# Product of probabilities and values with its operands swapped, and the pieces put in another order

## The chip, the cores and the metric

The kernel runs on the 8 cores of one Trainium2 chip, all with the same program and each on its own 16 of the 128 sequences. The metric is device time in microseconds (us) of the slowest core.

## What is computed

The reference runs four blocks over x (128 sequences of 64 tokens, 128 features). Block 0 is a routed mixture of experts with a single-head attention; blocks 1 to 3 are transformer layers with a self-attention, a cross-attention to a context of the same size, and a two-layer perceptron (adaptive layer norms, gates in layers 1 and 2, rotary positions in layer 3). What the change touches is the middle of each of the six attentions, with 16 heads of 8 features:

```python
scores = jnp.einsum('bqhd,bkhd->bhqk', q, k) * scale
w = jax.nn.softmax(scores, axis=-1)
out = jnp.einsum('bhqk,bkhd->bqhd', w, v)
```

All data are 32-bit floats.

## The kernel before, in words

A core's 16 sequences make four groups of four (256 tokens); the groups are numbered 0 to 3 and have buffers of their own. The work of a group is a chain of some 270 pieces: a piece is a few instructions of one engine. A piece's name is a stem, a layer and a part: `mix1s` is the stem `mix` in layer 1's self-attention (`s`; `x` is the cross-attention, `a`, `b`, `m` the three norms of a layer, `2c` the norm of the context for layer 2). All pieces of all groups stand in one hand-made table, `PLACES` (lines 31 to 344), with one number for each group. `Timetable` sorts the pieces by it; every engine then runs its own pieces in that order and waits on semaphores where an operand is not ready. So an engine that meets a piece whose input is late holds up all its later pieces. The costs in `Timetable` (`PE_MM`, `PE_MIX` and so on) only decide which of the eight PSUM banks a product gets.

The six attentions run like this:

- `sa`, `s` (TensorE, L758): scores from tiles of 32 rows by 64 columns, queries stationary; keys masked by head are in `km`, which GpSimd (`kp`, L954) and a DMA (`km`) fill.
- `sub0`, `sub1` (VectorE, L980 and L982): maximum of each head and row, and its subtraction, on half of the heads each; in layer 1's cross-attention also the mask (L976).
- `turn0`, `turn1` (TensorE, L773): eight transposes each, so that the keys lie on partitions.
- `exp0`, `exp1` (ScalarE, L908): exponential from PSUM into `pT`, 128x1024 each.
- `v`, `vb` (TensorE L741, ScalarE L902): values, copied into `vb`, which holds for two sequences at once the values of a head and zeros beside them.
- `mix` (TensorE, L787 and L792): the product. Stationary are 32 columns of `vb`, moving are 64 queries of `pT`; 32 such products give the values times the exponentials, features on partitions. Then 8 products with ones from the constants as stationary and 256 queries moving give the sums of the exponentials, laid out in the same way. All 40 use tiles of 128 rows by 32 columns, four side by side.
- `rec` (ScalarE, L916 and L918): one over the sum, as exp(-ln(sum)), on 128x256.
- `oT` (VectorE, L989): product of the two, which is the transposed attention output, and `p` (TensorE, L707 or L715) the projection from it.

The norms run as `st` (VectorE, L829 and L832), `rstd` (ScalarE, L839 and L841), `ap` (VectorE L850 or GpSimd L858), `nT` (TensorE transposes, L868) and `xn` (ScalarE, L878, L888 or L891). In a layer with gates the projection is followed by `gt` (VectorE, L997), `bk` (two transposes, L722) and `x` (VectorE, L1012).

Block 0 begins with `k0`, `ap0` (GpSimd), `nT0`, `xn0`, and `s0` (TensorE, L1021), and has at the program's start also products of weights with each other (`fold v p0`, `fold v p1`, `fold e p0`, `fold e p1`: L1402), a product for the router (`route p`: L1458) and one for a table (`tab0 p`: L1490). `zero` (GpSimd, L1602 to L1604) clears three buffers of a group.

A matmul of 32-bit floats is two MATMUL records in the trace, each with its weight load (PEld); a transpose is one. So `mix` is 64 records of L787 and 16 of L792.

## Time and profile before

| | |
|---|---|
| median of 3 runs | 356.45 us |
| lowest and highest | 354.12, 356.48 us |
| profiled execution, span of its slowest core (core 2) | 353.9 us |
| spans of the eight cores | 349.5 to 353.9 us |
| mean granted TensorE clock of the cores | 0.990 to 0.998 |

The time of a run is the slowest core's span with what lies around it; the profiled execution has only its span recorded, 2.55 us below the median of the runs and 0.2 us below the fastest of them. Sums that are made against the trace start from 353.9 us, and the same difference is then taken from the median. TensorE has at least one matmul in flight for 88% of the span, VectorE is busy for 73%, ScalarE for 62%, GpSimd for 26%. Matmuls are pipelined, so the busy time of a group of them is a little longer than the time until the next group can start; the chain of waits shows the latter.

### The profile page before, as it was taken

Reading aid. Unit: us, or ns where it says so; the run is one execution under the profiler, and the core shown is the slowest. Engines: PE = TensorE matmul, PEld = TensorE weight load, DVE = VectorE, ACT = ScalarE, POOL = GpSimd, SP = SyncE. Lnnn points to the kernel's source line nnn. Section 1 sums busy time; section 2 is a strip of 40 time slices with the busy share of each in tenths; the row PEclk is TensorE's granted clock in tenths of the full one; section 3 lists DMA queues with packets and bytes.
Section 4 is the critical chain, followed back from the end, with each engine's and each line's share of the span. In section 5 each row is a group of like instructions: output and inputs, shape, how many; then the busy total and the mean of one; then the engine's idle time right before and its main releaser. Section 6 shows DMA issues by size and latency. Waiting matters only on the chain.

```text
span 353.9 us, 10632 instructions; the slowest of 8 cores (349.5 to 353.9 us)
## 1 busy us (share of the span) xinstructions
PE 309.8 (88%) x4352; PEld 236.5 (67%) x4352; DVE 259.1 (73%) x606; ACT 219.1 (62%) x516; POOL 92.2 (26%) x116
## 2 busy tenths in 40 slices
PE   2599999998989998978999999898898777877995
PEld 1388889787756785766866776676675545655784
DVE  2023376878789898995778985869999999998511
ACT  2524464556755658669895666875986354832891
POOL 4721000220463028002356116103204442320110
PEclk9999999999999999999999999999999899998999
DMA  6840250144003000000200000000000000000001
GB/s 138 249 155 0 20 141 0 53 85 141 10 22 110 9 3 3 2 3 9 77 9 18 4 17 2 3 2 9 9 2 10 18 6 13 2 9 2 4 15 45
DMA packets 9823, 12.63 MB, mean 36 GB/s; under 512 B 1688, under 2 KB 7856, under 8 KB 9776
## 3 DMA queue, kind: packets, MB, share of 16 engines
q1 hardware_dynamic: 9776, 11.96, 12.3%
q8 instruction: 35, 0.57, 0.7%
q14 instruction: 12, 0.10, 0.1%
HBM read 9.84 MB, written 0.54 MB: 29 GB/s over the span
## 4 chain that ended last, share of the span: by engine, by line
PE 53%; DVE 26%; ACT 11%; issue 3%; DMA 2%; POOL 2%; SPq 2%; DVEq 0%; POOLq 0%
PE pair L707 10%; PE pair L730 9%; PE pair L773 6%; DVE mx L980 6%; DVE wide L982 6%; PE pair L758 5%; PE pair L787 3%; PE pair L792 3%; ACT wide L908 3%; DMA w0h<-in_hidden_dram 2%; DVE stats L829 2%; PE pair L803 2%; PE pair L807 2%; DVE x L1012 2%; PE pair L868 2%
## 5 line engine op out<-in xcount | busy, mean ns | idle before, releaser
L954 POOL TENSOR_SCALAR km<-kT,konst 128x256 f32<-128x256 f32 x48 | 44.0, 928 | 138.4 <-ACT kT L817 55.2
L908 ACT ACTIVATE wide<-pair 128x1024 f32<-128x1024 f32 x48 | 48.6, 1023 | 30.0 <-PE pair L773 29.7
L773 PE MATMUL pair<-konst,wide 128*128 128x128 f32 x384 | 51.4, 280 | 4.4 <-DVE wide L982 4.1
L773 PEld LDWEIGHTS pair<-konst,wide 128*128 128x128 f32 x384 | 43.4, 143 | 15.4 <-DVE wide L982 7.8
L980 DVE TENSOR_REDUCE mx<-pair 128x16 f32<-128x1024 f32 x40 | 48.6, 1216 | 4.7 <-PE pair L758 4.4
L982 DVE TENSOR_TENSOR wide<-pair,mx 128x1024 f32<-128x1024 f32 x40 | 49.0, 1225 | 1.4
L858 POOL TENSOR_SCALAR wide<-x,mv,rstd 128x128 f32<-128x128 f32 x32 | 25.7, 810 | 73.5 <-ACT rstd L841 73.4
L878 ACT ACTIVATE xn<-pair,table 128x64 f32<-128x64 f32 x112 | 35.8, 406 | 10.5 <-PE pair L868 10.4
L758 PE MATMUL pair<-km,qT 32*64 32x256 f32 x768 | 31.2, 400 | 3.5 <-ACT wide L1364 0.8
L1012 DVE TENSOR_TENSOR x<-pair,x 128x256 f32<-128x256 f32 x40 | 16.8, 420 | 23.5 <-PE pair L803 10.3
L787 PE MATMUL pair<-wide,vb 128*32 128x64 f32 x1536 | 26.4, 220 | 3.4 <-ACT wide L908 2.3
L787 PEld LDWEIGHTS pair<-wide,vb 128*32 128x32 f32 x1536 | 23.1, 110 | 8.3 <-ACT wide L908 3.8
L792 PE MATMUL pair<-wide,konst 128*32 128x256 f32 x384 | 26.3, 380 | 1.1 <-issue 1.1
L829 DVE BATCH_NORM_STATS2 stats<-x 128x6 f32<-128x128 f32 x80 | 19.4, 285 | 9.4 <-DMA x<-in_x_dram 8.3
L868 PE MATMUL pair<-konst,wide 128*128 128x128 f32 x88 | 18.5, 296 | 6.9 <-POOL wide L858 6.2
L730 PE MATMUL pair<-xn,layer 128*128 128x256 f32 x96 | 23.7, 387 | 0.6 <-ACT xn L878 0.5
L707 PE MATMUL pair<-xn,layer 128*128 128x256 f32 x72 | 22.4, 397 | 2.0 <-ACT wide L908 0.8
L839 ACT ACTIVATE rstd<-mv,konst 128x2 f32<-128x2 f32 x44 | 12.9, 294 | 14.6 <-DVE mv L832 14.4
L868 PEld LDWEIGHTS pair<-konst,wide 128*128 128x128 f32 x88 | 10.9, 147 | 16.5 <-POOL wide L858 8.7
L758 PEld LDWEIGHTS pair<-km,qT 32*64 32x64 f32 x768 | 12.9, 131 | 12.8 <-issue 6.3
L902 ACT ACTIVATE vb<-pair 64x256 f32<-64x256 f32 x48 | 18.0, 375 | 5.4 <-PE pair L741 4.7
L850 DVE TENSOR_SCALAR wide<-x,mv,rstd 128x128 f32<-128x128 f32 x48 | 14.6, 353 | 8.4 <-ACT rstd L841 8.3
(145 smaller groups left out, 574.5 us busy)
## 6 DMA issues: line engine op xcount, KB each, us to landing
layer<-in_layer_dram SPq DMA_DIRECT2D x3, 896.0 KB, 7.1
layer<-in_layer_dram SPq DMA_DIRECT2D x3, 512.0 KB, 4.9
km<-kT SPq DMA_DIRECT2D x48, 32.0 KB, 1.8
w0h<-in_hidden_dram SPq DMA_DIRECT2D x3, 450.0 KB, 8.8
wide<-probs_by_expert SPq DMA_DIRECT2D x4, 256.0 KB, 4.1
x<-in_x_dram SPq DMA_DIRECT2D x4, 128.0 KB, 5.1
ctx<-in_ctx_dram SPq DMA_DIRECT2D x4, 128.0 KB, 7.3
wide<-probs_by_expert SPq DMA_DIRECT2D x4, 128.0 KB, 4.1
```

Of the source, the lines that this page charges most:

```text
L707: ins = pe.matmul(b[0:w.shape[-1], 0:T], w, m, start=(i == 0), stop=(i == len(pairs) - 1))
L730: ins = pe.matmul(b[:, n * T:(n + 1) * T], w, m, start=(i == 0), stop=(i == len(pairs) - 1))
L758: ins = pe.matmul(b[64 * b2:64 * b2 + 64, a:a + 256].rearrange("q (j k) -> q j k", j=JH), G.qT[rows, tok:tok + S], G.km[rows, :, tok:tok + ...
L773: ins = pe.transpose(b[:, t:t + 128], G.ss[:, 2 * c + rr, a:a + 128], ident)
L787: pe.matmul(b[32 * m:32 * m + 32, a:a + S], G.vb[:, b2, p, m, odd * PV:odd * PV + 2 * PV], G.pT[:, p, 2 * m + odd, 64 * b2:64 * b2 + 64], ...
L792: ins = pe.matmul(b[32 * m:32 * m + 32, T:2 * T].rearrange("f (p q) -> f p q", p=2), one, G.pT[:, :, 2 * m + odd, :], start=not odd, stop= ...
L868: ins = pe.transpose(b[:, t * 128:(t + 1) * 128], out[:, t, :], ident)
L878: act.activation(dst[:, q * S:(q + 1) * S], tile(name)[:, q * S:(q + 1) * S], ACT.Identity, scale=table[:, scale, seq:seq + 1], bias=table ...
L908: act.activation(G.pT[:, :, 4 * c:4 * c + 4, :].rearrange("k p h q -> k p (h q)"), two_banks(name)[:].rearrange("k (p n) -> k p n", p=2), ...
L954: pool.tensor_scalar(G.km[:, j, :], G.kT[:], konst[:, K_OWN + j:K_OWN + j + 1], None, ALU.mult)\
L980: dve.tensor_reduce(top, heads(s), AX_X, ALU.max).then_inc(*tick("dve", ("max", G.n, tag, c)))
L982: dve.tensor_tensor(heads(ss), heads(s), top.unsqueeze(2).broadcast_to((128, 4 * JH, S)), ALU.subtract)\
```

## The change

- `mix` has its operands swapped. For each of the 8 pairs of heads, each of the two halves of the tokens and each 32 queries, the 32 queries of `pT` are stationary and 18 columns of `vb` are moving: 8 values of one head and a one, 8 values of the other head and a one. That is 64 products on tiles of 128 rows by 32 columns, four side by side as before. The ninth column of a head is its sum of exponentials, so the 8 products with the ones are gone. The first 32 products wait for `exp0` only, the others for `exp1` too.
- The result has queries on partitions. `norm` (VectorE) takes the reciprocal of the 32 sums of each partition and multiplies 128x256 by it; `turn` (TensorE) transposes the result with two transposes; `oT` (ScalarE) copies it out of PSUM. `rec` on ScalarE, with its logarithm and exponential, is gone, and so is the old `oT` on VectorE.
- `vb` is 128x576 instead of 128x768, and `zero` writes the ones into it with two more memsets after a wait for the first ones. The constants lose 48 columns (262 instead of 310).
- `PLACES` is a new table with all pieces in another order, and the costs of `Timetable` are other numbers. In it `mix` is booked with 0.95 us instead of 1.915, a change of TensorE's tile shape with 0.095, and GpSimd's `ap` with 1.55 instead of 0.90.

```diff
 PLACES = {
...
-    "zero": "49 8 141 4",
+    "zero": "43 40 38 83",
...
-    "mix1s": "270 303 393 358",
+    "mix1s": "274 315 409 358",
...
-                self.vb = own("vb", [128, 2, GB // 2, HP // 2, 3 * PV])
+                self.vb = own("vb", [128, 2, GB // 2, HP, PV])
...
-                self.rec = own("rec", [128, T])
+                self.rec = own("rec", [128, TT * NH])
+                self.mixed = own("mixed", [128, TT, D])
...
             for c in range(2):
                 pe.wait_ge(*done("pT", G.n, tag, c))
-            for p in range(2):
-                for b2 in range(2):
-                    for odd in range(2):
-                        for m in range(HP // 2):
-                            a = (2 * p + b2) * S
-                            pe.matmul(b[32 * m:32 * m + 32, a:a + S], G.vb[:, b2, p, m, odd * PV:odd * PV + 2 * PV],
-                                      G.pT[:, p, 2 * m + odd, 64 * b2:64 * b2 + 64], start=not odd, stop=bool(odd))
-            for odd in range(2):
-                one = konst[:, K_ONE + odd * PV:K_ONE + odd * PV + 2 * PV]
-                for m in range(HP // 2):
-                    ins = pe.matmul(b[32 * m:32 * m + 32, T:2 * T].rearrange("f (p q) -> f p q", p=2), one,
-                                    G.pT[:, :, 2 * m + odd, :], start=not odd, stop=bool(odd))
+                for h in range(HP // 2 * c, HP // 2 * (c + 1)):
+                    for p in range(TT):
+                        a = (p * HP + h) * PV
+                        for q in range(0, 128, QT):
+                            ins = pe.matmul(b[q:q + QT, a:a + PV], G.pT[:, p, h, q:q + QT], G.vb[:, q // S, p, h, :], start=True, stop=True)
...
-        def act_mix(act, G, tag):
-
-            name, rec = (G.n, tag, "o"), G.rec[:]
-            act.wait_ge(*done("mm", name))
-            act.activation(rec, tile(name)[:, T:2 * T], ACT.Ln).then_inc(*tick("act", ("ln sum", G.n, tag)))
-            act.wait_ge(*done("ln sum", G.n, tag))
-            act.activation(rec, rec, ACT.Exp, scale=-1.0).then_inc(*tick("act", ("rec", G.n, tag)))
...
         def dve_mix(dve, G, tag):
...
+            heads = tile(name)[:, 0:TT * NH * HV].rearrange("q (h w) -> q h w", w=HV)
+            dve.wait_ge(*done("mm", name))
+            dve.reciprocal(G.rec[:], heads[:, :, HD]).then_inc(*tick("dve", ("rec", G.n, tag)))
             dve.wait_ge(*done("rec", G.n, tag))
-            dve.tensor_tensor(G.oT[:], tile(name)[:, 0:T], G.rec[:], ALU.mult)\
-                .then_inc(*tick("dve", ("free", name), ("oT", G.n, tag)))
+            dve.tensor_tensor(G.mixed[:].rearrange("q t (h d) -> q (t h) d", d=HD), heads[:, :, 0:HD],
+                              G.rec[:].unsqueeze(2).broadcast_to((128, TT * NH, HD)), ALU.mult)\
+                .then_inc(*tick("dve", ("free", name), ("mixed", G.n, tag)))
+
+        def pe_turn_mix(pe, G, tag):
+
+            pe.wait_ge(*done("mixed", G.n, tag))
+            b = claim(pe, (G.n, tag, "oT"))
+            for t in range(TT):
+                ins = pe.transpose(b[:, t * 128:(t + 1) * 128], G.mixed[:, t, :], ident)
+            ins.then_inc(*tick("pe", ("mm", (G.n, tag, "oT"))))
...
+            put(G, "turn" + tag, "pe", 2 * PE_TURN, lambda pe: pe_turn_mix(pe, G, tag), "norm" + tag, takes=[((tag, "oT"), 1)])
+            put(G, "oT" + tag, "act", ACT_256, lambda act: act_out(act, G, (tag, "oT"), G.oT[:], 0.0, ("oT", G.n, tag)), "turn" + tag, gives=[(tag, "oT")])
...
-                pool.memset(G.vb[:], 0.0).then_inc(*tick("pool", ("zeroed", n)))
+                pool.memset(G.vb[:], 0.0).then_inc(*tick("pool", ("blank", n)))
+                pool.wait_ge(*done("blank", n))
+                for e in range(2):
+                    pool.memset(G.vb[:].rearrange("k b p h w -> k (b p h) w")[S * e:S * e + S, :, HV * e + HD:HV * e + HV], 1.0)\
+                        .then_inc(*tick("pool", *([("zeroed", n)] if e else [])))
```

Of the new order three places matter to the prediction. A row below is an engine's instruction: line, operation, the tile written, the tiles read, and its shape; the lines are those of the kernel that the row is of.

TensorE at the program's start, before; L1402 on `w0h` is `fold v`, L868 is `nT0`, L1458 is `route p`, L1021 is `s0`:

```order
L1402 MATMUL pair<-foldT 128x128
L707 MATMUL pair<-cT_all,w0k 128x256 x2
L1402 MATMUL pair<-w0h,foldT 128x450
L868 MATMUL pair<-konst,wide 128x128 x2
L1458 MATMUL pair<-w0h,cond_of_pairs 128x4 x8
L1021 MATMUL pair<-kT,xn 64x64 x4
L1402 MATMUL pair<-w0h,foldT 128x450
L868 MATMUL pair<-konst,wide 128x128 x2
L1490 MATMUL pair<-condT,w0h 128x16 x7
L1402 MATMUL pair<-w0o,foldT 128x128 x2
L1402 MATMUL pair<-cols,w0o 128x3
L1021 MATMUL pair<-kT,xn 64x64 x4
```

The same place now, where L871 is `nT0`, L1027 is `s0`, L1409 on `w0h` is `fold v`, L1068 is `turn0` of block 0 and L1465 is `route p`:

```order
L1409 MATMUL pair<-foldT 128x128
L717 MATMUL pair<-cT_all,w0k 128x256 x2
L871 MATMUL pair<-konst,wide 128x128 x4
L1027 MATMUL pair<-kT,xn 64x64 x8
L1409 MATMUL pair<-w0h,foldT 128x450 x2
L1068 MATMUL pair<-konst,wide 64x128 x4
L1465 MATMUL pair<-w0h,cond_of_pairs 128x4 x8
L1497 MATMUL pair<-condT,w0h 128x16 x7
```

`nT0` and `s0` of two groups have moved ahead of the products with `w0h`, and both halves of `fold v` ahead of `route p`.

TensorE around two `mix` pieces of layer 1, before (L773 is `turn0` or `turn1`, L758 is half of the scores):

```order
L758 MATMUL pair<-km,qT 64x256 x8
L773 MATMUL pair<-konst,wide 128x128 x8
L787 MATMUL pair<-wide,vb 32x64 x32
L792 MATMUL pair<-wide,konst 32x256 x8
L787 MATMUL pair<-wide,vb 32x64 x32
L792 MATMUL pair<-wide,konst 32x256 x8
L773 MATMUL pair<-konst,wide 128x128 x8
```

The first `mix` of layer 1 now (L796), with its `turn` (L995) four rows below and its projection (L717 on `oT`) after three more:

```order
L768 MATMUL pair<-km,qT 64x256 x16
L871 MATMUL pair<-konst,wide 128x128 x2
L796 MATMUL pair<-vb,wide 32x18 x64
L717 MATMUL pair<-cT_all,layer 128x256
L717 MATMUL pair<-xn,layer 128x256
L1497 MATMUL pair<-silT,layer 128x16 x6
L995 MATMUL pair<-konst,mixed 128x128 x2
L717 MATMUL pair<-xn,layer 128x256
L751 MATMUL pair<-layer,xn 64x64 x8
L732 MATMUL pair<-konst,wide 128x128 x2
L717 MATMUL pair<-oT,layer 128x256
```

The two products of `mix` have become one row of 64, and other groups' products stand between `mix` and `turn`, and between `turn` and the projection.

VectorE in layer 3 now; L984 and L986 are `norm`, L974 and L976 the halves of `sub`, L921 to L926 the rotation of keys:

```order
L984 RECIPROCAL rec<-pair 128x32
L986 TENSOR_TENSOR mixed<-pair,rec 128x256
L974 TENSOR_REDUCE mx<-pair 128x16
L976 TENSOR_TENSOR wide<-pair,mx 128x1024
L974 TENSOR_REDUCE mx<-pair 128x16
L976 TENSOR_TENSOR wide<-pair,mx 128x1024
L921 TENSOR_TENSOR kT<-pair,konst 128x256
L922 STREAM_SHUFFLE rot<-pair 128x256
```

In the kernel before, one such place reads as follows (L980 and L982 are the halves of `sub`, L989 is the old `oT`):

```order
L980 TENSOR_REDUCE mx<-pair 128x16
L982 TENSOR_TENSOR wide<-pair,mx 128x1024
L989 TENSOR_TENSOR oT<-pair,rec 128x256
L980 TENSOR_REDUCE mx<-pair 128x16
L982 TENSOR_TENSOR wide<-pair,mx 128x1024
L927 TENSOR_TENSOR qT<-pair,konst 128x256
```

Each attention has one VectorE instruction more, and it stands in the same queue as the long ones of `sub`.

## Rows read from the trace of the kernel before

**Rows 1.** The page: busy time of the engines

```profile
PE 309.8 (88%) x4352; PEld 236.5 (67%) x4352; DVE 259.1 (73%) x606; ACT 219.1 (62%) x516; POOL 92.2 (26%) x116
```

**Rows 2.** Windows: stretch, its length, then busy us of each engine

```profile
0.00:16.00 16.00, 5.11 (x11) 2.68 (x11) 2.81 (x13) 6.83 (x14) 9.12 (x18) 1.00 0.73 189
16.00:30.00 14.00, 14.00 (x66) 12.13 (x67) 3.60 (x16) 3.41 (x10) 4.74 (x7) 1.00 0.42 126
78.00:240.00 162.00, 149.41 (x2508) 111.57 (x2508) 131.78 (x276) 115.67 (x271) 49.36 (x59) 1.00 0.08 26
240.00:335.00 95.00, 79.06 (x1373) 55.97 (x1372) 86.55 (x202) 57.38 (x131) 23.85 (x27) 0.96 0.03 8
```

**Rows 3.** Windows, L787 alone: its records, 64 to a mix

```profile
78.00:240.00 162.00, 16.46 (x960) 14.41 (x960) 1.00 0.08 26
```

**Rows 4.** The page: engines' shares of the chain that ended last

```profile
PE 53%; DVE 26%; ACT 11%; issue 3%; DMA 2%; POOL 2%; SPq 2%; DVEq 0%; POOLq 0%
```

**Rows 5.** The chain in order of time (start, length, what): two mixes of layer 1, back to back

```profile
121.52 1.03 PE pair L787 x64
122.55 0.86 PE pair L792 x16
123.41 0.89 PE pair L787 x64
```

**Rows 6.** The same view, layer 3: the last mix

```profile
331.55 1.10 PE pair L787 x64
332.65 0.86 PE pair L792 x16
```

**Rows 7.** The same view: products with 4 columns moving, and two transposes

```profile
62.71 0.79 PE pair L1092 x8
...
98.90 0.22 PE pair L868 x2
```

**Rows 8.** Windows, weight loads alone, in the first 30 ns of a mix

```profile
110.00:110.03 0.03, 0.02 (x4) 1.00 0.00 0
```

**Rows 9.** Groups by line and shape: busy us, mean ns of one

```profile
L918 ACT ACTIVATE rec<-rec 128x256 f32<-128x256 f32 x24 | 10.0, 417 | 0.8
L989 DVE TENSOR_TENSOR oT<-pair,rec 128x256 f32<-128x256 f32 x24 | 9.9, 418 | 4.5 <-ACT rec L918 4.2
L916 ACT ACTIVATE rec<-pair 128x256 f32<-128x256 f32 x24 | 9.2, 382 | 18.2 <-PE pair L792 18.0
L817 ACT ACTIVATE kT<-pair 128x256 f32<-128x256 f32 x4 | 1.5, 374 | 0.3 <-PE pair L707 0.3
```

**Rows 10.** Single lines: durations min/median/max of small VectorE operations

```profile
L1048 DVE RECIPROCAL mx<-mx x4: 166/166/167, 21.5 to 38.4; 128x2 f32<-128x2 f32 x4
L1046 DVE TENSOR_REDUCE mx<-wide x4: 280/283/286, 21.2 to 38.1; 128x2 f32<-128x128 f32 x4
```

**Rows 11.** Timeline of the start: GpSimd's and TensorE's work before 16 us

```profile
12.05 1.84 PE L1402 MATMUL pair<-w0h,foldT 128*128 128x450 f32 x2 [2.21 <-DMA w0h<-in_hidden_dram]
12.15 1.57 POOL L858 TENSOR_SCALAR wide<-x,mv,rstd 128x128 f32<-128x128 f32 x2 [1.70 <-ACT rstd L841]
```

**Rows 12.** The chain in order of time from 15.99 us on

```profile
15.99 3.55 PE pair L1458 x16
...
20.17 1.80 PE pair L1402 x2
21.97 0.43 PE pair L868 x2
22.39 2.80 PE pair L1490 x14
...
26.45 0.63 PE pair L1021 x8
```

**Rows 13.** Waits of TensorE: in total, times, longest

```profile
PE pair L868 <- POOL wide L858: 6.2, 5, 2.1
```

**Rows 14.** Groups: the longer VectorE operation of `sub`

```profile
L982 DVE TENSOR_TENSOR wide<-pair,mx 128x1024 f32<-128x1024 f32 x40 | 49.0, 1225 | 1.4
```

722 lines of the change are left out of this document (366 added, 356 removed).

## The prediction

> **What bounds the kernel now.** I read the page's engine line first [rows 1]. TensorE has work in flight for 88% of the span, VectorE is busy for 73%, ScalarE for 62%. An average hides where it matters, so the windows come next [rows 2]. The reader is to see four stretches. Until 16 us TensorE works 5.11 us and otherwise waits for weights to land. From 16 to 30 us it never stops. From 78 to 240 us (layers 1 and 2) TensorE is busy for 149.4 of 162 us (92%), VectorE for 131.8 (81%). From 240 to 335 us (the end of layer 2, and layer 3) it is the other way round: VectorE 86.6 of 95 us (91%), TensorE 79.1 (83%). Third, the chain that ended last [rows 4] lies on TensorE for 53% of the span, on VectorE for 26%, on ScalarE for 11%. So TensorE time saved in the third stretch should shorten the run, VectorE time added in the fourth should lengthen it, and ScalarE time hardly counts.
>
> **The mix on TensorE.** A mix is 64 records of L787 and 16 of L792. On the chain it takes 1.03 + 0.86 = 1.89 us; the next one, right behind it and with the same tile shape, takes 0.89 us for its 64 records, so 0.14 us of the 1.03 is the start after another shape [rows 5]. In layer 3 it is 1.10 + 0.86 us [rows 6].
>
> The new mix has 128 records with 18 columns moving instead of 64, four tiles side by side. No row has that shape, so I bound it. In the old form a round of four records takes 4 x 0.89/64 = 55.6 ns. If only the moving columns counted, it would be 55.6 x 18/64 = 15.6 ns, and 32 rounds with the start would be 0.64 us: the lower end. If records can't follow each other faster than the 13.9 ns seen there (0.89/64), 128 of them with the start take 1.92 us: the upper end. Between them lies the weight load, which doesn't shrink with the moving columns. Eight products with 128 stationary and only 4 moving columns take 0.79 us [rows 7], 98.8 ns each, which can only be the load; 32 stationary columns are a quarter of that, 24.7 ns. The four loads of a round can overlap, since four start within the first 30 ns of a mix [rows 8]. That gives 32 x 24.7 ns + 0.14 us = 0.93 us. I take 1.00 us, because each round must also hand over from load to product, which costs some 2 ns a round.
>
> The Trainium skill ("TensorE: Matmul & The Clock Gate", LDWEIGHTS) has the load at its columns divided by 1.2 in ns, 107 ns for 128 columns and 26.7 ns for 32; by that the mix would be 0.99 us, and the trace's 98.8 ns is near it.
>
> Each mix is followed by a new piece `turn` with two transposes, 0.22 us [rows 7]. So TensorE has 1.00 + 0.22 = 1.22 us where it had 1.89: 0.67 us less. With the two ends it is 1.03 us less to 0.25 us more.
>
> 15 of the 24 mixes lie between 78 and 240 us (960 records of L787 [rows 3]; 24 by the count of L989 [rows 9]). TensorE binds there for 92% of the time, so I count nine tenths: 15 x 0.67 x 0.9 = **9.0 us less** (13.9 less to 3.4 more). Of the 9 later ones only two stand on the chain, the last ones [rows 6]: 2 x 0.67 = **1.3 us less** (2.1 less to 0.5 more).
>
> **VectorE.** The old `oT` is 0.42 us; the new multiplication has the same 256 elements and also one operand in PSUM, so it costs the same (strides of 9 elements and a repeated operand are in no row; the broadcast of L982 runs at 1.2 ns an element [rows 14], so I keep 0.42). New is a reciprocal of 32 elements. One of 2 elements takes 0.166 us and a reduction of 128 elements 0.283 us [rows 10]: these are the ends, and I take 0.20, near the first. Between 78 and 240 us it lies in VectorE's free fifth. After 240 us it counts fully: 9 x 0.20 = **1.8 us more** (1.5 to 2.5).
>
> **ScalarE.** It loses 0.382 + 0.417 us and gains a copy of 128x256 like L817's 0.374 [rows 9], 10 us less in all. It is off the path, and I cost it at nothing (1 less to nothing). After a mix the way to the projection was 0.38 + 0.42 + 0.42 = 1.22 us without hand-overs; it becomes 0.20 + 0.42 + 0.22 + 0.37 = 1.21, with one hand-over more and TensorE's and VectorE's queues in it. What covers it is the order: by the rows in the change's section three to four products of other groups stand between `mix` and `turn`.
>
> **The new order at the start.** Before, `nT0` and `s0` of the first groups, the second half of `fold v` and `route p` stood behind products that wait for `w0h`. The first `fold v` starts at 12.05 us, `route p` at 15.99 us, each on the landing of its weights [rows 11, 12], and from there TensorE is never free. Now both halves of `fold v` and both early `nT0` and `s0` stand ahead of `route p`. What leaves the stretch after 15.99 us is 0.63 + 1.80 + 0.43 + 0.63 = 3.49 us [rows 12], where L1021 stands a second time at 19.54 us, and it fits before: 12.05 + 2 x 1.80 = 15.65 us. It needs group 0's `ap0` earlier, which stood on GpSimd at 12.15 us [rows 11] and is now its first piece. The price is that `zero` comes later; three of its pieces now stand behind the two `ap0`, so block 0's copy `pd0` may wait a little. I take **3.0 us less** (3.5 less to nothing).
>
> **The new order elsewhere.** TensorE waits 6.2 us in five places for GpSimd's `ap` [rows 13], which the old table books too short (0.90 against 1.57 us for the two [rows 11]). A better placing can save part of this; no row says how much, and any new order can place something worse. I take **1.5 us less** (6 less to 4 more).
>
> **Sum.** -9.0 - 1.3 + 1.8 - 3.0 - 1.5 = -13.0 us. Against the profiled execution: 353.9 - 13.0 = 340.9 us of span. Its span is 2.55 us below the median of the runs, so the forecast is 356.45 - 13.0 = **343.4 us**.
>
> **The rivals.**
>
> *Records don't follow faster than before* (chance 0.12). For it: 13.9 ns is the shortest mean distance that any row shows. Against it: that distance comes with 64 moving columns, whose passage alone explains it, and four loads start within 30 ns. The mix would take 1.92 us and TensorE 0.25 us more with the `turn`: 15 x 0.25 x 0.9 + 2 x 0.25 = 3.9 more, + 1.8 - 3.0 - 1.5 = +1.2 us, 357.7 us: no change.
>
> *VectorE takes over in layers 1 and 2* (chance 0.10). With 15 reciprocals it has 134.8 us of work there, in a stretch that shrinks from 162 to 153: 88%. `sub` is on the chain there already [rows 4]. If about half of the 9.0 us is lost, the time is 348.4 us, still faster.
>
> *TensorE stops at `turn`* (chance 0.05, slower). `turn` waits for `norm`, and `norm` stands in VectorE's queue among pieces of `sub`, each of two operations of 1.2 us [rows 14]. If the order has too little between `mix` and `turn`, TensorE stands still with all groups' work behind it. From (13.0 + 3.6)/24 = 0.69 us a mix it outweighs everything and costs 1%. With 0.8 us, two thirds of one such operation, it is 24 x 0.8 = 19.2 us, and the time 362.6 us. Against it: the rows of the new order show cover at the first mixes; in layer 3 two halves of `sub` stand right behind a `norm`.
>
> *The weight loads of the four tiles don't overlap* (chance 0.02, slower). Then 128 loads of 24.7 ns are 3.16 us, a mix with its `turn` 3.52 us, 1.63 more than before: 13.5 x 1.63 + 2 x 1.63 = 25.3, + 1.8 - 4.5 = +22.6 us, 379 us. Against it speak 64 records in 0.89 us, which is 13.9 ns for each load and product.
>
> The Trainium skill ("TensorEngine Tiling (Array Packing)", Instruction Overhead) gives every matmul some 60 cycles however few columns move, 25 ns at 2.4 GHz. If this held for the array as a whole, 128 records would take 3.2 us, which is the last rival's time; the trace's 13.9 ns contradicts that. If it holds for each tile, a round is 25 ns, as long as the load, and my sum stands.
>
> **How the numbers follow.** My forecast has 0.71, the rivals 0.12, 0.10, 0.05 and 0.02. About 1% (3.6 us) is what a measurement can tell from no change. Faster by over 1%: 0.71 + 0.10 = 0.81. Within 1%: 0.12. Slower: 0.05 + 0.02 = 0.07. Range: the three cases at 357 us and above hold 0.19, so the range must reach over nearly all of the others. Downwards, the ends of the order (6 instead of 1.5) and of the mix (0.64 us: 4.9 + 0.8 less) would not come together; half of them gives 334 us. Upwards, an order that gains nothing (+1.5), a start that gains 1 us (+2) and the second rival (+5) with a dearer reciprocal (+0.7) give 353, and I go to 354 us.
>
> **What would show it.** In the profile after: 64 new products in about 1.0 us on the chain (1.9 for the first rival, 3.3 for the last), a `turn` of 0.22 us, TensorE's busy time lower by some 14 us, ScalarE's by 10, VectorE's higher by 4 to 5; `route p` still starting at 16 us and `tab0 p` (L1490) starting right behind it, not at 22.39 us [rows 12]; no wait of TensorE on the `norm` above some 5 us in all. Wrong would be: a mix of 1.6 us or more, TensorE waiting for `norm` over 15 us, VectorE busy over 90% already before 240 us, or a `zero` that keeps `pd0` and with it block 0 waiting for several us.

## The result, and the profile after

| | us |
|---|---|
| median of the runs, before | 356.45 (354.12 to 357.23) |
| median of the runs, after | 370.96 (370.45 to 374.27) |
| ratio after / before | 1.045, 95% interval 1.039 to 1.051 |
| forecast | 343.4 (334 to 354) |
| span of the profiled execution after | 369.0 (core 2; the eight cores have 362.9 to 369.0) |

The kernel became 4.5% slower where 3.7% faster was forecast. The miss is 27.6 us. In some executions of these kernels the cores of one die show a lower granted clock and the time is some per cent longer; medians are over all executions, ratios over those without this.

The page of the kernel after: busy time of the engines, the granted clock in 40 slices, and the shares of the chain that ended last. They answer to [rows 1] and [rows 4].

```profile
PE 308.5 (84%) x5552; PEld 250.4 (68%) x5552; DVE 265.5 (72%) x630; ACT 218.2 (59%) x500; POOL 94.6 (26%) x124
...
PEclk9969999989899999899999878998999899997599
...
PE 54%; DVE 17%; ACT 12%; issue 9%; DMA 5%; POOL 2%; SPq 1%; DVEq 0%; POOLq 0%
```

TensorE is busy for as long as before (308.5 after 309.8 us, though its share fell from 88% to 84%), VectorE's share of the chain fell, and yet the span grew by 15 us. What grew is "issue", from 3% to 9% of the chain: time in which an engine waited for nothing that the profile shows.

The same stretches as in [rows 2], after (columns: stretch, length, busy us of PE, PEld, DVE, ACT and POOL, granted clock, DMA share, GB/s):

```profile
0.00:16.00 16.00, 8.65 (x30) 4.64 (x31) 4.84 (x24) 6.22 (x14) 8.20 (x20) 1.00 0.80 182
16.00:30.00 14.00, 14.00 (x74) 12.74 (x73) 2.03 (x8) 6.00 (x17) 6.23 (x13) 0.76 0.45 138
78.00:240.00 162.00, 140.24 (x3084) 111.37 (x3085) 129.91 (x280) 105.50 (x241) 52.32 (x60) 0.94 0.07 21
240.00:335.00 95.00, 73.56 (x1800) 58.86 (x1802) 86.11 (x189) 55.19 (x122) 21.39 (x24) 0.96 0.03 8
```

In the third stretch, where TensorE was busy for 149.4 us, it is now busy for 140.2: it stands idle for 22 of 162 us. VectorE has not taken over (129.9 after 131.8, which is 80%). What was added to this stretch is idle time, not work of an engine. The clock is lower as well: 0.94 after 1.00.

TensorE's waits after (in total, times, longest), which show what it stands idle for:

```profile
PEld pair L796 <- issue: 21.7, 17, 2.6
...
PE pair L796 <- issue: 18.9, 10, 2.5
...
PE pair L871 <- issue: 2.3, 1, 2.3
...
PE pair L871 <- POOL wide L861: 2.1, 3, 0.7
```

L796 is the new product. Its records stop ten times for 18.9 us in all, one more stop stands at L871: 21.2 us. Now the timeline of TensorE, at one mix that stops and at one that doesn't (start, length, what, idle time before it):

```profile
199.53 1.12 PE L796 MATMUL pair<-vb,wide 128*32 128x18 f32 x111
203.00 0.33 PE L796 MATMUL pair<-vb,wide 128*32 128x18 f32 x17 [2.35 <-issue]
...
305.31 1.27 PE L796 MATMUL pair<-vb,wide 128*32 128x18 f32 x128
```

A stop lies in the middle of a mix: 111 of its 128 records run, then nothing for 2.35 us, then the other 17. All its operands were there. The chain in order of time has the same stops on the path (start, length):

```profile
124.27 2.53 issue
...
146.05 2.54 issue
...
200.65 2.35 issue
...
216.70 2.37 issue
...
325.19 2.15 issue
...
335.21 2.47 issue
```

What TensorE waited for is found in a row that is easily passed over, the queue by which the instructions themselves come (page, DMA queues: packets, MB, share of 16 engines):

```profile
q8 instruction: 45, 0.74, 0.9%
```

0.74 MB in 45 transfers are 16 KB each. An instruction has 64 bytes (the Trainium skill, "Perfetto Trace Analysis", The 4-stage abstract model), so one transfer is 256 instructions. Counting TensorE's program gives 11,516: four for a product of 32-bit operands (two weight loads, two matmuls), two for a transpose, one for a wait that stands alone. 11,516/256 is 45.0, so these are TensorE's transfers. The kernel before has 9,117 (35.6 times 256) and 35 transfers.

A new mix is 128 loads and 128 matmuls: 256 instructions, one whole transfer, within 1.1 us. The old one was 160 in 1.9 us.

Then I numbered the stops. These are the stops over 0.7 us inside a mix, by the number of TensorE's load or matmul that came after the stop (`data`), and by its number in the whole program, waits counted (`all`):

```
after, core 0:  data 1124 2868 3612 5582 6334 7070 7569 10051 10555 10806
                all  1212 3004 3772 5820 6588 7356 7868 10428 10940 11196
                mod 256: 188 in all ten
after, core 2:  data 2868 3612 5582 6334 7070 7569 10051 10555 10806; mod 256: 188 in all nine
```

The eight cores stop at ten instructions in all (eight to ten of them in each core; with the stop at L871 nine to eleven, some 20 to 22 us), and each of these is 188 more than a multiple of 256. The transfers' own times in the trace settle what the stops wait for. The eight cores have 81 stops over 0.7 us at such a place, the one at L871 among them, and every one ends 1.2 to 1.6 us after the 16 KB with the next instructions have arrived; at 203.00 us, for instance, TensorE goes on after a transfer from 200.38 to 201.72 us. So TensorE stops at the edge between two transfers and waits for the next one, and no stop over 0.7 us in a mix stands elsewhere.

### The profile page after: what moved, and what is told of

Its sections match the earlier page's. It is cut to its first block, busy times and chain, and to the rows that moved or that the text cites. A ratio compares the mean times of both kernels' runs of the same rounds, so it can differ in the third digit from the quotient of the medians.

```text
span 369.0 us, 13048 instructions; the slowest of 8 cores (362.9 to 369.0 us)
## 1 busy us (share of the span) xinstructions
PE 308.5 (84%) x5552; PEld 250.4 (68%) x5552; DVE 265.5 (72%) x630; ACT 218.2 (59%) x500; POOL 94.6 (26%) x124
## 4 chain that ended last, share of the span: by engine, by line
PE 54%; DVE 17%; ACT 12%; issue 9%; DMA 5%; POOL 2%; SPq 1%; DVEq 0%; POOLq 0%
PE pair L740 10%; PE pair L717 8%; PE pair L783 7%; PE pair L796 6%; PE pair L768 5%; DVE mx L974 4%; ACT wide L911 4%; DVE wide L976 3%; PE pair L871 3%; ACT xn L881 3%; PE pair L810 2%; PE pair L751 2%; PE pair L806 2%; POOL wide L861 2%; PE pair L1497 2%
## 5 line engine op out<-in xcount | busy, mean ns | idle before, releaser
L948 POOL TENSOR_SCALAR km<-kT,konst 128x256 f32<-128x256 f32 x48 | 45.7, 962 | 163.9 <-ACT kT L820 99.4
L783 PE MATMUL pair<-konst,wide 128*128 128x128 f32 x384 | 54.9, 291 | 8.1 <-DVE wide L976 5.5
L783 PEld LDWEIGHTS pair<-konst,wide 128*128 128x128 f32 x384 | 47.0, 150 | 14.8 <-DVE wide L976 8.8
L796 PE MATMUL pair<-vb,wide 128*32 128x18 f32 x3072 | 34.5, 188 | 22.0 <-issue 18.9
L974 DVE TENSOR_REDUCE mx<-pair 128x16 f32<-128x1024 f32 x40 | 48.6, 1215 | 4.5 <-PE pair L768 4.0
L796 PEld LDWEIGHTS pair<-vb,wide 128*32 128x32 f32 x3072 | 31.0, 111 | 29.6 <-issue 21.7
L976 DVE TENSOR_TENSOR wide<-pair,mx 128x1024 f32<-128x1024 f32 x40 | 49.0, 1224 | 1.4
L881 ACT ACTIVATE xn<-pair,table 128x64 f32<-128x64 f32 x112 | 35.8, 410 | 17.1 <-PE pair L871 16.7
L768 PE MATMUL pair<-km,qT 32*64 32x256 f32 x768 | 29.6, 412 | 4.4 <-ACT vb L905 1.8
L842 ACT ACTIVATE rstd<-mv,konst 128x2 f32<-128x2 f32 x44 | 12.9, 293 | 25.6 <-DVE mv L835 25.2
L871 PE MATMUL pair<-konst,wide 128*128 128x128 f32 x88 | 20.3, 322 | 6.0 <-issue 2.3
L717 PE MATMUL pair<-xn,layer 128*128 128x256 f32 x72 | 22.5, 408 | 1.0 <-ACT xn L881 0.8
L984 DVE RECIPROCAL rec<-pair 128x32 f32<-128x32 f32 x24 | 8.4, 349 | 19.9 <-PE pair L796 19.9
L768 PEld LDWEIGHTS pair<-km,qT 32*64 32x64 f32 x768 | 16.1, 137 | 9.5 <-issue 1.9
L740 PEld LDWEIGHTS pair<-xn,layer 128*128 128x128 f32 x96 | 17.7, 195 | 4.0 <-ACT xn L881 1.5
L820 ACT ACTIVATE oT<-pair 128x256 f32<-128x256 f32 x24 | 9.1, 384 | 19.0 <-PE pair L995 18.9
```

The costliest lines, as they stand in the source:

```text
L717: ins = pe.matmul(b[0:w.shape[-1], 0:T], w, m, start=(i == 0), stop=(i == len(pairs) - 1))
L740: ins = pe.matmul(b[:, n * T:(n + 1) * T], w, m, start=(i == 0), stop=(i == len(pairs) - 1))
L768: ins = pe.matmul(b[64 * b2:64 * b2 + 64, a:a + 256].rearrange("q (j k) -> q j k", j=JH), G.qT[rows, tok:tok + S], G.km[rows, :, tok:tok + ...
L783: ins = pe.transpose(b[:, t:t + 128], G.ss[:, 2 * c + rr, a:a + 128], ident)
L796: ins = pe.matmul(b[q:q + QT, a:a + PV], G.pT[:, p, h, q:q + QT], G.vb[:, q // S, p, h, :], start=True, stop=True)
L871: ins = pe.transpose(b[:, t * 128:(t + 1) * 128], out[:, t, :], ident)
```

## The experiments

Times are medians; the kernel before, run beside them, had 355.6, 354.9 and 354.8 us in the three sets (e1 to e4, e5 to e8, e9 to e12). Ratios are to it.

**e1_old_order.** The new product in the order of before. Beside the functions of the new product it has this edit of before:

```diff
-            put(G, "rec" + tag, "act", ACT_256 + ACT_SBUF, lambda act: act_mix(act, G, tag), "mix" + tag, table=EXP_TABLE)
-            put(G, "oT" + tag, "dve", DVE_256, lambda dve: dve_mix(dve, G, tag), "rec" + tag, gives=[(tag, "o")])
+            put(G, "norm" + tag, "dve", DVE_256 + DVE_SMALL, lambda dve: dve_mix(dve, G, tag), "mix" + tag, gives=[(tag, "o")])
+            put(G, "turn" + tag, "pe", 2 * PE_TURN, lambda pe: pe_turn_mix(pe, G, tag), "norm" + tag, takes=[((tag, "oT"), 1)])
+            put(G, "oT" + tag, "act", ACT_256, lambda act: act_out(act, G, (tag, "oT"), G.oT[:], 0.0, ("oT", G.n, tag)), "turn" + tag, gives=[(tag, "oT")])
...
-    "mix1s": "270 303 393 358",
-    "rec1s": "271 309 394 359",
-    "oT1s": "272 310 395 365",
+    "mix1s": "270 304 396 360",
+    "norm1s": "271 305 397 361",
+    "turn1s": "276 314 404 367",
+    "oT1s": "277 315 405 368",
```

> The new product in the order of the kernel before: norm at the old oT's place, turn behind about half of the TensorE pieces that stand between mix and the projection, then oT. Supply theory (TensorE runs out of instructions in a mix: 256 of them in 1.1 us, and each fetch of 16 KB takes some 2.6 us until work goes on): the idle time without a cause (issue) at the mix stays at 15 us or more, and the time lies at 362 to 376 us. Order theory (the product gains, the new order loses): issue at the mix is small and the time lies under 352 us.

Measured: 395.8 us, ratio 1.116 (1.104 to 1.127). TensorE's waits in it (L792 is the mix, L991 the `turn`):

```profile
PE pair L792 <- issue: 16.7, 12, 2.5
...
PE pair L991 <- DVE mixed L982: 5.8, 7, 1.6
PE pair L721 <- ACT oT L816: 5.4, 7, 1.6
```

The stops are here as well, as expected, but the time is 20 us above the 362 to 376 us that were expected with them. The old order adds waits: 5.8 us at `turn`, after 1.6 us in the changed kernel, and 5.4 us of the projection for the copy `oT` (L721), after 0.6. TensorE is also busy for 324.8 us, after 308.5, at a granted clock of 0.921 in this core. How the rest divides was not tried.

**e2_new_order.** The old product in the new order: before with the changed kernel's table alone.

```diff
-    "mix1s": "270 303 393 358",
-    "rec1s": "271 309 394 359",
-    "oT1s": "272 310 395 365",
+    "mix1s": "274 314 405 356",
+    "rec1s": "279 320 406 360",
+    "oT1s": "280 321 407 361",
```

> The old product in the new order: rec and oT take the place of norm. Supply theory: issue waits of TensorE under 5 us in all, TensorE's mean clock back at 0.98 or above, 348 to 360 us. Order theory: the time stays at 366 us or above without any issue waits.

Measured: ratio 1.030 (1.022 to 1.039), from two of its five executions, with 364.7 and 366.5 us; the first is the profiled one. In its mixes the matmuls of L787 wait once for issue:

```profile
PE pair L787 <- issue: 1.0, 1, 1.0
```

So the new order by itself makes hardly any stops, but with the old product, for whose longer mixes it was not made, it costs 3%. The time lies between the two accounts that were set against each other, 348 to 360 us if only the supply counted and 366 us or above if the order did all, and the clock, expected at 0.98 or above, was 0.962 to 0.981. So the new order is no gain by itself. How much of the changed kernel's time is its doing is not known from this run.

**e3_64_queries.** The changed kernel with products of 64 queries in place of 32: half the instructions, the same result.

```diff
-QT = 32
+QT = 64
```

> The changed kernel with 64 instead of 32 queries stationary: 32 products for a mix in place of 64, so half of its instructions, two tiles side by side instead of four. Supply theory: issue at the mix falls from 19 to under 5 us, a mix takes some 1.85 us instead of 1.1 without its stops, and the time falls to 350 to 362 us. Rival (the mix's own length decides): 0.75 us more for each of 24 mixes, 378 us or above.

Measured: 352.7 us (350.4 us in the three executions that the ratio counts), ratio 0.985 (0.977 to 0.993), below both kernels. A mix is now longer (timeline, TensorE) ...

```profile
81.03 2.05 PE L796 MATMUL pair<-vb,wide 128*64 128x18 f32 x64
```

... 2.05 us after 1.27. The pages' rows of this line (busy us, mean ns, idle before) in the changed kernel and here:

```profile
L796 PE MATMUL pair<-vb,wide 128*32 128x18 f32 x3072 | 34.5, 188 | 22.0 <-issue 18.9
...
L796 PE MATMUL pair<-vb,wide 128*64 128x18 f32 x1536 | 49.6, 213 | 2.5 <-ACT wide L911 2.3
```

The mixes keep TensorE busy for 15.1 us more, their stops are gone, and the kernel is 18 to 20 us faster. That alone speaks for the count of instructions and against TensorE's work as the bound.

**e4_split.** The kernel before with each product of 64 columns cut in two of 32: the same work, 128 more instructions to a mix.

```diff
-                    for odd in range(2):
-                        for m in range(HP // 2):
-                            a = (2 * p + b2) * S
-                            pe.matmul(b[32 * m:32 * m + 32, a:a + S], G.vb[:, b2, p, m, odd * PV:odd * PV + 2 * PV],
-                                      G.pT[:, p, 2 * m + odd, 64 * b2:64 * b2 + 64], start=not odd, stop=bool(odd))
+                    for u in range(0, S, 32):
+                        for odd in range(2):
+                            for m in range(HP // 2):
+                                a = (2 * p + b2) * S + u
+                                pe.matmul(b[32 * m:32 * m + 32, a:a + 32], G.vb[:, b2, p, m, odd * PV:odd * PV + 2 * PV],
+                                          G.pT[:, p, 2 * m + odd, 64 * b2 + u:64 * b2 + u + 32], start=not odd, stop=bool(odd))
```

> The kernel before with each of the mix's 32 products of 64 queries split into two of 32 queries: the same columns, 64 more records and 128 more instructions for a mix, the same order. Supply theory: issue waits at the mix grow to 10 us or more in all, and the time rises to 364 to 376 us. Rival (only the array's time counts): a round of four is 31.6 ns instead of 55.6 for half of the columns, 0.15 us more for a mix, at most 360 us.

Measured: 384.0 us, and 378.6 us in the one of four executions whose two dies had the same clock, above the 364 to 376 us expected. Of the profile only cores 4 to 7 are read, with clocks of 0.982 to 0.991: their spans are 369.6 to 375.3 us, some 21 us over before. Core 4's waits (L788 is the cut product, L793 the sums):

```profile
PE pair L788 <- issue: 8.9, 7, 1.9
...
PE pair L793 <- issue: 3.8, 2, 2.0
```

Its stops over 0.7 us too stand 188 past a multiple of 256 (eight in core 0, with those at the sums). So the stops don't need the new product, the new order or the new buffers: the old kernel stops when it has more instructions. How much of the 21 us they are was not separated from the longer mixes. And as the clock of these four cores is 0.98 or above, a low clock is not what makes the stops.

**e5_streams.** The changed kernel with three streams behind its end, 512 products each.

```diff
+STREAMS = (32, 18), (32, 64), (64, 18)
...
+                for n in range(NS):
+                    pe.wait_ge(stored[n], 16)
+                for rows, moving in STREAMS:
+                    for i in range(512):
+                        q, h = i * rows % 128, i // 4 % 8
+                        pe.matmul(pair[0][q:q + rows, h * 64:h * 64 + moving], G0.pT[:, 0, h, q:q + rows], G0.ss[:, 0, 0:moving], start=True, stop=True)
```

> The changed kernel with three streams behind its end, once everything is stored: 512 products each (two records a product), of 32 queries x 18 columns as in its mix, 32 queries x 64 columns as in the old mix, and 64 queries x 18 columns. Unhindered, by the mixes' own records, they take 1024 x 8.5 ns = 8.7 us, 1024 x 16.1 ns = 16.5 us and 1024 x 31 ns = 31.7 us, and need 256 instructions in 1.1, 2.06 and 3.96 us. Theory supply (TensorE runs out of instructions, and a fetch of 256 takes some 2.5 us): the first two streams are held at one fetch per 2.4 to 3.6 us, so 19 to 29 us each and about alike though one needs twice the time of the other unhindered, with 'issue' ahead of their records; the third is not held, 31 to 33 us. Rival (the stops come from the order, the buffers or the banks around the mixes): all three run at the mixes' rate, 8.7, 16.5 and 31.7 us, with no idle time for issue.

Measured: 480.0 us. The timeline of TensorE from the first stream on:

```profile
367.37 2.06 PE L1683 MATMUL pair<-wide 128*32 128x18 f32 x224 [2.61 <-DMA out_dram<-x]
371.57 1.26 PE L1683 MATMUL pair<-wide 128*32 128x18 f32 x128 [2.14 <-issue]
375.58 1.92 PE L1683 MATMUL pair<-wide 128*32 128x18 f32 x128 [2.74 <-issue]
379.03 1.91 PE L1683 MATMUL pair<-wide 128*32 128x18 f32 x128 [1.54 <-issue]
...
401.13 1.99 PE L1683 MATMUL pair<-wide 128*32 128x64 f32 x128 [1.46 <-issue]
404.87 1.99 PE L1683 MATMUL pair<-wide 128*32 128x64 f32 x128 [1.75 <-issue]
408.34 1.99 PE L1683 MATMUL pair<-wide 128*32 128x64 f32 x128 [1.48 <-issue]
...
423.00 54.93 PE L1683 MATMUL pair<-wide 128*32 128x64 f32 x1056 [2.01 <-issue]
```

This is the disputed cost by itself. After the first 224 records (448 instructions were there when it began) the records come in portions of 128, which with their loads are 256 instructions, and the portions start 3.46 us apart (375.58 to 379.03, 404.87 to 408.34), sometimes 3.7 to 4.0. It makes no difference whether 18 or 64 columns move. The last row holds the end of the second stream (32 records) and all of the third, with 64 queries: it needs 54.93 x 256/(2 x 1056) = 6.7 us for 256 instructions and never stops. So the supply is 256 instructions in 3.46 us at best, 13.5 ns each, and the mix wants them at 1.1 us/256 = 4.3 ns each. The transfers' times in core 2 show what the 3.46 us consist of: a transfer starts 1.0 to 1.7 us after TensorE has passed an edge, takes 0.9 to 1.4 us, and TensorE goes on 1.2 to 1.5 us after its end. The first two streams took some 27 and 29 us, where 19 to 29 us each were expected; the third was expected at 31 to 33 us and took 54 us, at the lower clock.

The Trainium skill ("Runtime: NRT & Kernel Launch", Instruction fetch mechanics) has the blocks of 256 instructions, fetched one ahead while the current one runs, and that fits the portions and the edge at 188. It also has the fetch hidden, since instructions are dispatched more slowly than blocks arrive, and room for 2048 of TensorE's. By that the mixes would not stop at all. Here the measurements decide: no more than 448 were ahead, and TensorE stood still for 25.6 us ahead of the streams' matmuls.

The windows over the streams (first, second, and two of the third; busy PE, busy PEld, granted clock) show a second thing, to which I come back:

```profile
367.00:397.00 30.00, 16.11 (x1120) 15.16 (x1121) 0.60 0.02 4
397.00:423.00 26.00, 13.96 (x897) 12.86 (x896) 1.00 0.02 4
423.00:450.00 27.00, 27.00 (x536) 26.91 (x537) 0.52 0.01 3
450.00:478.00 28.00, 27.93 (x524) 27.81 (x522) 0.50 0.01 2
```

**e6_old_order_64.** e1_old_order with 64 queries a product.

```diff
-QT = 32
+QT = 64
```

> The new product in the old order (395.8 us with 32 queries a product) with 64 queries a product, half the instructions. Theory supply: what e1_old_order had of stops for issue (16.7 us on TensorE in its slowest core) goes and each mix grows from 1.1 to 2.0 us, of which 24 x 0.9 lies partly beside other waits: 376 to 388 us, below e1_old_order. Rival (the order alone makes e1_old_order slow, its stops are idle time anyway): the longer mixes come on top, 400 to 415 us. In both it stays above 365 us if the new product needs the new order.

Measured: 385.5 us, ratio 1.084 (1.079 to 1.088), so 10 us below e1_old_order with more work on TensorE (338.7 us busy). The new product does far better in the new order, and in both orders it is faster with fewer instructions.

**e7_two_halves.** The changed kernel with each mix in two pieces of 128 instructions (`pe_mix` makes one half at a call) and other work of TensorE between them where the table could be had so.

```diff
-            put(G, "mix" + tag, "pe", PE_MIX, lambda pe: pe_mix(pe, G, tag), "exp0" + tag, "exp1" + tag, "vb" + tag, takes=[((tag, "o"), 1)], grid=COLUMNS_OF_32)
+            put(G, "lead" + tag, "pe", PE_MIX / 2, lambda pe: pe_mix(pe, G, tag, 0), "exp0" + tag, "vb" + tag, takes=[((tag, "o"), 1)], grid=COLUMNS_OF_32)
+            put(G, "mix" + tag, "pe", PE_MIX / 2, lambda pe: pe_mix(pe, G, tag, 1), "lead" + tag, "exp1" + tag, grid=COLUMNS_OF_32)
...
-    "mix1s": "274 315 409 358",
+    "lead1s": "270 308 407 351",
...
+    "mix1s": "277 317 414 362",
```

> The changed kernel with each mix of 256 instructions cut into two pieces of 128, and the order moved so that other work of TensorE stands between the halves, some 2 us of it in most of the 24 by the planner's numbers; same products, same number of instructions. Theory supply by burst (a fetch of 2.5 us is not covered by what is left in the queue when short products drain it): the idle time for issue on TensorE falls from 21 us to 8 to 15 us, the time to 360 to 369 us, though the order itself is worth some us less. Rival (what counts is the number of instructions of the whole program, or the lower clock, not the burst): idle time for issue stays at 18 to 24 us and the time at 370 to 378 us.

Measured: 354.2 us, ratio 0.999 (0.995 to 1.002): 17 us faster than the changed kernel with the same products and the same 45 transfers, better than expected. Its waits:

```profile
PE pair L804 <- issue: 7.1, 8, 1.9
```

18.9 us have become 7.1. It is the burst that stops TensorE, not the total of instructions. The order was moved too, so the 17 us are not the stops' alone for certain; what that order is worth by itself was not tried.

**e8_64_new_order.** e3_64_queries with the measured costs of the mix and the `norm` in the planner (the model of the engines' queues with which the table is searched), and the table searched again for them.

```diff
-PE_MM, PE_TURN, PE_SCORES, PE_MIX, PE_REGRID = 0.432, 0.1095, 0.96, 0.95, 0.095
+PE_MM, PE_TURN, PE_SCORES, PE_MIX, PE_REGRID = 0.432, 0.1095, 0.96, 1.93, 0.095
...
-            put(G, "norm" + tag, "dve", DVE_256 + DVE_SMALL, lambda dve: dve_mix(dve, G, tag), "mix" + tag, gives=[(tag, "o")])
+            put(G, "norm" + tag, "dve", DVE_256 + 2 * DVE_SMALL, lambda dve: dve_mix(dve, G, tag), "mix" + tag, gives=[(tag, "o")])
```

> 64 queries a product as in e3_64_queries (352.7 us), with the costs of the mix and its normalisation set to what the traces showed (1.93 and 0.66 us in the planner) and the order searched again for them, about 6 us shorter by the planner. Theory: the planner's gain carries over in part, since the stops for issue are few: 345 to 351 us, ratio 0.97 to 0.985. Rival: the order is no longer what holds it (TensorE's own work and the clock are), so no gain: 351 to 356 us.

Measured: 357.2 us, ratio 1.006 (1.003 to 1.009). The expected gain didn't come: the time is above both ranges that were given, and it is slower than e3_64_queries. The planner's 6 us are worth nothing here; why was not followed up.

**e9_shift_168.** The changed kernel with 168 more instructions at TensorE's head and nothing else moved. This tells a stop that belongs to a place in the program's bytes from one that belongs to a mix.

```diff
+                    for i in range(42 if name == "fk" else 0):
+                        q = i % 4 * 32
+                        pe.matmul(b[q:q + 32, 400:418], foldT[:, 1, q:q + 32], foldT[:, 0, 0:18], start=True, stop=True)
```

> The changed kernel with 168 more instructions at TensorE's head (42 products of 32 x 18 into a spare corner of a bank), while it waits for its weights anyway; nothing else moves. In the changed kernel and in e1_old_order and e7_two_halves every stop of over 0.7 us inside a mix stands at an instruction whose number in TensorE's program, waits counted, is 188 more than a multiple of 256, in every core. Theory supply in blocks of 256: the stops again stand at numbers 188 more than a multiple of 256, so at other products than before, for instance at TensorE's data instructions 3698, 9388 and 10139 in place of 2868, 7569 and 10555; with F of 3.8 us from block to block a replay of the trace of core 2 gives 23.8 us of stops in place of 14.7, so some 9 us more: 375 to 384 us. Rival (the stops belong to certain mixes, by what is in front of them or by their buffers): they stay at the same products, and the time stays at 371 +- 2 us.

Measured: 367.8 us, ratio 1.037 (1.033 to 1.042). The stops over 0.7 us in its mixes, in core 2 (the numbering of the changed kernel is 168 less):

```
data 2625 6334 6833 7326 9060 10052 10307; all of them mod 256: 188
in the changed kernel's numbers: 2457 6166 6665 7158 8892 9884 10139
```

None is a product at which core 2 of the changed kernel stopped, and all stand at the edge of a transfer, in all eight cores. So the stops belong to the edges, as expected. The size was wrong: a replay of the trace, with a fixed time from block to block, wanted 9 us more, and the kernel shows 3 us less, which its interval and the changed kernel's (1.039 to 1.051) don't tell from no change. The replay also named stops that didn't come, at 3698 and 9388. The replay let each transfer start when the one before was used up; the trace shows that some start 3 to 5 us later than others, and what delays them stays open.

**e10_halves_shift_64.** e7_two_halves with 64 more instructions at the head.

```diff
+                    for i in range(16 if name == "fk" else 0):
+                        q = i % 4 * 32
+                        pe.matmul(b[q:q + 32, 400:418], foldT[:, 1, q:q + 32], foldT[:, 0, 0:18], start=True, stop=True)
```

> e7_two_halves (354.2 us) with 64 more instructions at TensorE's head, the shift at which the replay of its trace gives the fewest stops (1.6 to 2.6 us in place of 3.7 to 4.4). Theory supply in blocks: 1 to 4 us faster than e7_two_halves, 350 to 353 us, ratio to before 0.985 to 0.995, and idle time for issue at the mix's line below 4 us. Rival: what is left of stops in e7_two_halves costs nothing: 354 us as it was.

Measured: 350.4 us, ratio 0.985 (0.981 to 0.989), faster than e7_two_halves by 3.8 us for instructions that compute nothing that is used. Waits at the mix in its slowest core:

```profile
PE pair L804 <- issue: 4.7, 4, 1.6
```

They are 2.4 us less than in the slowest core of e7_two_halves, and not below the 4 us expected. So the stops explain a part of the 3.8 us; the rest is open.

**e11_reciprocal_twice.** e7_two_halves with the reciprocal computed twice.

```diff
+            dve.reciprocal(G.rec[:], heads[:, :, HD]).then_inc(*tick("dve", ("rec", G.n, tag, 0)))
+            dve.wait_ge(*done("rec", G.n, tag, 0))
```

> e7_two_halves with the reciprocal of the 32 sums computed twice, one after the other, in each of the 24 mixes: 24 x (0.35 us + a wait) = 9 us more of VectorE. It prices the reciprocal, which the prediction had at 0.20 us and 9 of 24 on the path. Theory of the prediction (9 of 24 on the path): 9 x 0.4 = 3.6 us more, 357 to 359 us. Rival (VectorE sets the pace in layers 1 and 2, nearly all of it shows): 8 to 10 us more, 362 to 365 us. Rival (all beside TensorE's work): within 1 us of 354.

Measured: 361.2 us, ratio 1.019 (1.014 to 1.023). Both reciprocals in the groups by line and shape (busy us, mean ns of one, idle before):

```profile
L995 DVE RECIPROCAL rec<-pair 128x32 f32<-128x32 f32 x24 | 8.6, 358 | 0.8
...
L993 DVE RECIPROCAL rec<-pair 128x32 f32<-128x32 f32 x24 | 8.5, 355 | 13.4 <-PE pair L804 13.2
```

The second one is 0.358 us and 0.8/24 = 0.03 us ahead of it, 24 x 0.39 = 9.4 us in all, and 7 us of it show in the time (by the two intervals, 5 to 9), between the two ranges that were given. In this kernel about three quarters of what stands behind a mix on VectorE is on the path: 18 of 24, not the 9 of the prediction.

**e12_64_again.** The kernel of e3_64_queries again, beside the last three, with no edit.

> e3_64_queries once more (it was 0.985 of before, interval 0.977 to 0.993), beside the three above on the same chip, to say which of the versions is the fastest: 349 to 354 us; ratio 0.98 to 0.993.

Measured: 351.5 us, ratio 0.990 (0.986 to 0.993). It is not told from e10_halves_shift_64 (the intervals overlap). Both are 1 to 1.5% faster than the kernel before.

**The stops of all kernels.** The same count for every one: the time that TensorE stood idle for more than 0.15 us at an edge and went on 1.0 to 1.75 us after the end of the next 16 KB transfer, in us, mean of the eight cores of the profiled execution.

| kernel | idle at edges | kernel | idle at edges |
|---|---|---|---|
| before | 1.8 | e6_old_order_64 | 0.0 |
| after | 22.1 | e7_two_halves | 6.2 |
| e1_old_order | 17.0 | e8_64_new_order | 0.0 |
| e2_new_order | 1.9 | e9_shift_168 | 20.4 |
| e3_64_queries | 1.0 | e10_halves_shift_64 | 4.7 |
| e4_split | 16.7 | e11_reciprocal_twice | 5.9 |

The kernels with 256 or more instructions in each uninterrupted mix have 17 to 22 us, those with 160 or fewer, or with the mix in two pieces, have 6 or less, in either order.

## Why the prediction was wrong

**What failed.** The sum's first term, "15 x 0.67 x 0.9 = 9.0 us less", and with it the next, "1.3 us less". They took TensorE's cost of a mix to be its loads and its moving columns. They left out that TensorE must also get the instructions. I saw that the records double ([rows 3] has 64 to a mix, the new one has 128) and took the doubling only as a question of how close records follow. The change traded moving columns for instructions, and those were the scarce thing: 256 of them in 1.1 us against a supply of 256 in 3.46 us. No rival had this mechanism. The nearest, records that don't follow closer than 13.9 ns, has another form: inside a burst they do follow closer, and the price comes as stops of up to 2.8 us where an edge between two transfers falls badly. Where was it to be seen before? Only in part: "issue" had 3% of the chain [rows 4], and the page has a row of the instruction queue (35 transfers), which the prediction did not use.

**The mix, 1.00 us: nearly right.** The undisturbed mix above takes 1.27 us from the first start to the last end. The last record itself has 0.18 us (L796's group has a mean of 188 ns), which leaves 1.09 us, or 34 ns for each of 32 rounds; round after round the records start 32 to 33 ns apart. The Trainium skill ("TensorE: Matmul & The Clock Gate", LDWEIGHTS) has 26.7 ns for a load of 32 columns, and by the trace a round is 5 to 7 ns more than that. I had taken 2 ns. The loads of four tiles overlap, and records follow closer than 13.9 ns (8.6 ns on average in such a mix): neither the first nor the last rival came true.

**`turn` and VectorE as the bound: not what happened.** The groups of the kernel after that answer to [rows 9, 10]:

```profile
L815 ACT ACT_TABLE_LOAD x13 | 16.7, 1283 | 0.9 <-PEq L1764 0.7
...
L1371 ACT ACT_TABLE_LOAD x9 | 11.5, 1283 | 0.2
...
L995 PE MATMUL pair<-konst,mixed 128*128 128x128 f32 x48 | 10.9, 314 | 3.2 <-DVE mixed L986 1.6 <-DVE wide L976 1.2 <-DVE mx L974 0.3
...
L986 DVE TENSOR_TENSOR mixed<-pair,rec 128x256 f32<-128x256 f32 x24 | 10.2, 425 | 0.8
...
L820 ACT ACTIVATE oT<-pair 128x256 f32<-128x256 f32 x24 | 9.1, 384 | 19.0 <-PE pair L995 18.9
...
L984 DVE RECIPROCAL rec<-pair 128x32 f32<-128x32 f32 x24 | 8.4, 349 | 19.9 <-PE pair L796 19.9
...
L1191 ACT ACT_TABLE_LOAD x3 | 3.8, 1283 | 0.1
```

TensorE's matmuls wait 3.2 us at `turn` (L995) in all, under the 5 us given as the mark. The multiplication is 0.425 us (0.42 forecast), the copy 0.384 (0.374).

**TensorE's busy time, "lower by some 14 us": it fell by 1.3.** In the groups by line and shape L787 and L792 had 52.7 us before (26.4 + 26.3); L796 has 34.5 and `turn` (L995) 10.9, together 7.3 less. All other groups, 2,432 records in either kernel, have 263.1 us after 257.1, so 6.0 us more for the same work. The lower clock below is one reason; what else is in it was not separated.

**The reciprocal, +1.8 us: mis-sized twice.** It takes 0.349 us, beyond the upper end of 0.283. That end was a reduction of 128 elements, another operation and no bound for this one. Between 2 elements (166 ns) and 32 (349 ns) lie 6.1 ns an element. And 18 of 24 show where I counted 9. If what e11_reciprocal_twice shows for its kernel holds for the changed one too, the term is 18 x 0.35 = 6.3 us, 4.5 us more than forecast.

**ScalarE, "10 us less in all": wrong.** It lost 0.9 us (219.1 to 218.2). The new order alternates its functions more often: with one more at another line there are 26 table loads of 1.283 us, 8 more than before, which is 10.3 us. No run shows what this cost.

**The start, -3.0 us: its mechanism was right, and about half of it was left.** TensorE's timeline after:

```profile
12.90 3.37 PE L1409 MATMUL pair<-w0h,foldT 128*128 128x450 f32 x4
...
16.55 1.85 PE L1465 MATMUL pair<-w0h,cond_of_pairs 128*128 128x4 f32 x16
18.37 2.11 PE L1497 MATMUL pair<-condT,w0h 128*128 128x16 f32 x14
```

Both halves of `fold v` stand ahead of `route p`, and `tab0 p` (L1497) starts at 18.37 us in place of 22.39 [rows 12], 4.0 us earlier. Of these, 1.7 us come from a shorter `route p` (1.85 after 3.55), which the prediction did not have: TensorE's clock rose from the lower to the higher level at 16.2 us, and before at 30.0 us (see the clock below). The other 2.3 us are the order's. At the first mix 1.4 us are left in all: it starts at 84.5 us, where it stood at 85.9.

**The order elsewhere, -1.5 us: its mechanism was right.** TensorE's wait for GpSimd's `ap` fell from 6.2 us [rows 13] to 2.1. That the new order gains 1.5 us as a whole is not shown: with the old product it cost 3% (e2_new_order).

**The ledger.** From the first mix (85.9 us in the chain) to the end of the last (332.65 + 0.86 [rows 6]) the kernel before took 247.6 us. After, the same stretch goes from 84.5 to 347.7 us, which is 263.2 us: 15.6 more. Stops are 21.2 us. If they show in full, the stretch without them would be 5.6 us shorter than before, where -9.0 - 1.3 + 1.8 - 1.5 = -10.0 was forecast. The 4.5 us of the reciprocal would fill that gap, but the 6.0 us of TensorE's other work could do so too; which of them did is not shown. That the stops show nearly in full is supported, not proved, by three kernels: with the idle time at edges down from 22.1 to 1.0, 6.2 and 4.7 us, e3_64_queries, e7_two_halves and e10_halves_shift_64 need 18 to 20, 17 and 21 us less, though each has something else changed as well (longer mixes, the order). From 350.4 us to the forecast 7 us remain, for which the stops that are left, the reciprocal and the clock are candidates.

**The clock.** Its mean is 0.935 to 0.958 in the eight cores after, and was 0.990 to 0.998 before. For the start these numbers mislead. The trace of the kernel before has no record of the clock until 27.8 to 31.5 us (30.0 in core 2), and where it has none, the views show 1.00, also in [rows 2]. The rows show another clock there: two transposes take 0.43 us at 21.97 us [rows 12] and 0.22 us at 98.90 [rows 7]. So until 30.0 us core 2 was at the lower of the two levels (1.2 and 2.4 GHz). After, the first record is of the higher level at 16.2 us, and from 19.6 to 26.4 us it was at the lower, hence the 0.76.

Behind the start, core 2 fell to the lower level eight times, for 40.9 us in all, and twice before, for 6.8 us, until the last mix is done. Five of the eight falls (98.1, 149.3, 203.9, 217.5 and 337.0 us) come while TensorE stands in a stop or within 1 us after one. So a part of the lower clock may be a consequence of the stops. How much time it costs was not separated.

## What to carry to other kernels

Count instructions as a cost of their own: a stretch that uses 256 of TensorE's in less than about 3.5 us lives on what was fetched ahead, some 450 at most here, and then stops, here for up to 2.8 us. When smaller tiles give the same work in fewer moving columns, compare the instructions in the burst with this supply before the columns; the larger tile (64 queries here) can win although TensorE then works longer. Where bursts can't be avoided, other work between their halves helped here (e7_two_halves), and "issue" in the chain and in the waits is to be looked at before an engine is called the bound.
